# Loading weights, biases and records in earlier stages, and folding small vector stages into their neighbours, in a four-layer graph network

## The diff under test

- The weight of "l0_w1" is loaded among the side loads of the `block_sums` stage before it. So are, in the `block_sums` stage of the layer before ("l1_a"), the relational weight, its root and its bias, into tiles that are allocated earlier.
- `dense` takes a weight that is there already (no load, no wait), and a piece of vector work `first` that VectorE does at its start. For "l2_w" that piece holds the copies of the records, the share and index work, and the clearing of the odd accumulator; their own stages are gone, and so is the load stage.
- `aggregate_kinds` loads the weights and biases of "l2_qkv" and adds the two accumulators at its end. `batch_norm` loads the weight of "l3_w".

```diff
--- before.py
+++ after.py
@@ -155,6 +155,7 @@
         self.block = sb("dst_block", [1, T], I32)
         columns = sb("dst_columns", [P, 4 * T], F32)
         self.record = columns[:, 0:EC * 4].rearrange("p (t c) -> p t c", c=4)
+        self.columns = columns
         self.other, self.low, self.kind, self.key = (columns[:, i * T:(i + 1) * T] for i in range(4))
         self.other = self.other.bitcast(I32)
         self.records = dram("dst_records", [P * T + P * EC, 4], F32)
@@ -823,7 +824,7 @@
         act.activation(self.y[:, :], self.a[:, :], ACT.Sqrt).then_inc(self.rooted, 1)
 
 
-def dense(nc, name, k, src, kc, nout, weight_loads, outs, finish=None, stores=(), ring=NB // DB):
+def dense(nc, name, k, src, kc, nout, weight_loads, outs, finish=None, stores=(), ring=NB // DB, first=None):
 
 
 
@@ -831,7 +832,7 @@
         f = Phase(nc, ctx, name)
         if finish is not None:
             finish.place(f)
-        w = f.sb("w", [P, kc, nout])
+        w, loads = (f.sb("w", [P, kc, nout]), ()) if callable(weight_loads) else (weight_loads, ())
         rows_t = f.sb("rows_t", [P, DB, kc, P])
         turn = [f.ps(f"turn{s}", [P, kc, P]) for s in range(2)]
         banks = 4 if nout <= 512 else 2
@@ -839,7 +840,8 @@
         stored = [f.sem(f"stored{r}") for r in range(ring)]
         loaded, turned, turned_copied, product, copied = (f.sem(n) for n in (
             "loaded", "turned", "turned_copied", "product", "copied"))
-        loads = weight_loads(w)
+        if callable(weight_loads):
+            loads = weight_loads(w)
 
         @block.sync
         def _(sp):
@@ -878,7 +880,8 @@
 
         @block.tensor
         def _(pe):
-            pe.wait_ge(loaded, 16 * len(loads))
+            if loads:
+                pe.wait_ge(loaded, 16 * len(loads))
 
             def product_of(it, j):
                 pe.wait_ge(turned_copied, it * DB + j + 1)
@@ -903,6 +906,8 @@
         @block.vector
         def _(dve):
             dve.sem_inc(copied, DB)
+            if first is not None:
+                first(dve, Chain(dve, f.sem("first")))
             for it in range(NB // DB):
                 if it >= ring:
                     dve.wait_ge(stored[it % ring], 16 * len(stores) * (it // ring))
@@ -1467,7 +1472,7 @@
     return last
 
 
-def aggregate_kinds(nc, name, k, moved, o, index, table, share, accs):
+def aggregate_kinds(nc, name, k, moved, o, index, table, share, accs, loads):
 
 
     with ExitStack() as ctx, nc.Block() as block:
@@ -1487,6 +1492,13 @@
                                "scaled", "tile_done", "added"))
 
         gather_rows(f, block, index, table, rows, H1, landed, tile_done)
+        loaded = f.sem("loaded")
+
+        @block.sync
+        def _(sp):
+            for dst, src in loads:
+                sp.dma_start(dst, src).then_inc(loaded, 16)
+            sp.wait_ge(loaded, 16 * len(loads))
 
         @block.vector
         def _(dve):
@@ -1516,6 +1528,8 @@
                     weigh(it, i)
                     add(it, i - 1)
                 add(it, NQ - 1)
+            dve.wait_ge(added, T + 4)
+            dve.tensor_tensor(accs[0][:, :], accs[0][:, :], accs[1][:, :], ALU.add)
 
         @block.scalar
         def _(act):
@@ -2135,7 +2149,7 @@
         ch.done(dve.scalar_tensor_tensor(of_body(self.out, it), self.left[:, :, :], -BIG, z, ALU.is_equal, ALU.mult))
 
 
-def batch_norm(nc, name, k, prepare, y, gamma, beta, x):
+def batch_norm(nc, name, k, prepare, y, gamma, beta, x, loads):
 
 
     with ExitStack() as ctx, nc.Block() as block:
@@ -2350,12 +2371,14 @@
                 pool.memset(x[:, (NB - 1) * C:NB * C], 0.0).then_inc(tail_zero, 1)
                 to_nodes.columns(pool, BESIDE_STORE, BESIDE_SUMS)
 
+            w1 = f.sb("w1", [P, C // P, CW])
+            loads += whole(A["L0_gnn_W1"])(w1)
             tail_zero = f.sem("tail_zero")
             block_sums(nc, "l0_a1", counts, g, Scaled(root_d, normed), beside=first_beside, filled=g_dram,
                        loads=loads, loads_after=tail_zero)
             with ExitStack() as c:
                 wide = c.enter_context(nc.sbuf_tensor("l0_wide", [P, NB * CW], F32))
-                dense(nc, "l0_w1", k, normed, C // P, CW, whole(A["L0_gnn_W1"]), [(0, CW, None, b1)],
+                dense(nc, "l0_w1", k, normed, C // P, CW, w1, [(0, CW, None, b1)],
                       HiddenNorm(gamma1, beta1, root_d, wide))
                 dense(nc, "l0_w2", k, wide, CW // P, C, whole(A["L0_gnn_W2"]), [(0, C, g, None)])
             block_sums(nc, "l0_a2", counts, g,
@@ -2364,63 +2387,61 @@
 
         clear_semaphores(nc)
 
+        by_kind = NREL * H1
+        l2_w = normed_ctx.enter_context(nc.sbuf_tensor("l2_weight", [P, C // P, by_kind + H1], F32))
+        bias = normed_ctx.enter_context(nc.sbuf_tensor("l2_bias", [P, H1], F32))
+        got = normed_ctx.enter_context(nc.sbuf_tensor("dst_got", [P, T, 4], F32))
+
 
         with ExitStack() as ctx:
             dense(nc, "l1_w", k, normed, C // P, C, whole(A["L1_gnn_W"]), [(0, C, g, None)])
-            got = ctx.enter_context(nc.sbuf_tensor("dst_got", [P, T, 4], F32))
+            wr = A["L2_gnn_rgcn_weight"]
             block_sums(nc, "l1_a", counts, g, ToStream(root_s, x, out=normed), turned=True,
-                       loads=[(got[:, :, :], by_dst.records[0:P * T].rearrange("(p t) c -> p t c", p=P))])
-
-            def take_records(dve, ch):
-                for column, to in enumerate((by_dst.other, by_dst.low, by_dst.kind, by_dst.key)):
-                    dve.tensor_copy(to, got[:, :, column])
-            vector_work(nc, "l1_records", take_records)
+                       loads=[(got[:, :, :], by_dst.records[0:P * T].rearrange("(p t) c -> p t c", p=P)),
+                              (bias[:, :], on_all(A["L2_gnn_rgcn_bias"])),
+                              (l2_w[:, :, by_kind:by_kind + H1], A["L2_gnn_rgcn_root"].rearrange("(k p) n -> p k n", p=P))]
+                       + [(l2_w[:, c, 0:by_kind].rearrange("p (r h) -> p r h", r=NREL),
+                           wr[:, c * P:(c + 1) * P, :].rearrange("r p h -> p r h")) for c in range(C // P)])
 
         clear_semaphores(nc)
 
 
         with ExitStack() as ctx:
             f = Phase(nc, ctx, "l2")
+            free = NB * C + NB * H1
+            qkv_w = both[:, free:free + 4 * C].rearrange("p (o n) -> p o n", o=1)
+            biases = [both[:, free + 4 * C + i * C:free + 5 * C + i * C] for i in range(4)]
+            qkv_loads = [(t, on_all(A[f"L2_gnn_{n}"])) for t, n in zip(biases, ("bq", "bk", "bv", "bskip"))]
+            qkv_loads += [(qkv_w[:, 0, i * C:(i + 1) * C], A[f"L2_gnn_{n}"]) for i, n in enumerate(("wq", "wk", "wv", "wskip"))]
             with normed_ctx, ExitStack() as inner:
                 fi = Phase(nc, inner, "l2r")
                 index = fi.sb("index", [P, T], I32)
                 index_f = fi.sb("index_f", [P, T])
+                h_odd = fi.sb("h_odd", [P, NB * H1])
                 with ExitStack() as dense_part:
-                    fd = Phase(nc, dense_part, "l2d")
-                    xw = fd.sb("xw", [P, RING * DB * NREL * H1])
-                    bias = fd.sb("bias", [P, H1])
+                    xw = Phase(nc, dense_part, "l2d").sb("xw", [P, RING * DB * NREL * H1])
+
                     def kind_rows(dve, ch):
+                        for column, to in enumerate((by_dst.other, by_dst.low, by_dst.kind, by_dst.key)):
+                            dve.tensor_copy(to, got[:, :, column])
                         ch.done(dve.tensor_scalar(share[:, :], share[:, :], 1.0, None, ALU.max))
                         dve.reciprocal(share[:, :], share[:, :])
-
                         ch.done(dve.tensor_copy(index_f[:, :], by_dst.other[:, :]))
                         dve.scalar_tensor_tensor(index[:, :], index_f[:, :], float(NREL), by_dst.kind[:, :],
                                                  ALU.mult, ALU.add)
-                    load(nc, "l2_load", [(bias[:, :], on_all(A["L2_gnn_rgcn_bias"]))], kind_rows)
-                    wr = A["L2_gnn_rgcn_weight"]
-                    by_kind = NREL * H1
-                    dense(nc, "l2_w", k, normed, C // P, by_kind + H1,
-                          lambda w: [(w[:, c, 0:by_kind].rearrange("p (r h) -> p r h", r=NREL),
-                                      wr[:, c * P:(c + 1) * P, :].rearrange("r p h -> p r h")) for c in range(C // P)]
-                          + [(w[:, :, by_kind:by_kind + H1], A["L2_gnn_rgcn_root"].rearrange("(k p) n -> p k n", p=P))],
+                        dve.memset(h_odd[:, :], 0.0)
+                    dense(nc, "l2_w", k, normed, C // P, by_kind + H1, l2_w,
                           [(0, by_kind, xw, None), (by_kind, H1, h, bias)],
-                          stores=[(xw, by_kind, table_r.rearrange("(n r) h -> n (r h)", r=NREL))], ring=RING)
-                h_odd = fi.sb("h_odd", [P, NB * H1])
-                vector_work(nc, "l2_z", lambda dve, ch: dve.memset(h_odd[:, :], 0.0))
```

(21 more changed lines are left out.)

## The computation

```python
def reference(x, src, dst, edge_type_8, ...):
    h = relu(layernorm(x)); x = x + L0(h)   # two gcn convolutions, W1 256->512, W2 512->256
    h = relu(layernorm(x)); x = x + L1(h)   # out = D^-1/2 (A + I)^T D^-1/2 (h @ W.T)
    h = relu(layernorm(x)); x = x + L2(h)   # relational conv, then attention, then batch norm
    h = relu(layernorm(x)); x = x + L3(h)   # h @ W_self + mean over edges of top32(h @ W_neigh)[src]

def L2(h):
    xw = einsum('nd,rdh->rnh', h, rgcn_weight)          # 8 kinds of edge, 256 -> 128
    m = xw[edge_type, src] / max(cnt[dst * 8 + edge_type], 1)
    h = segment_sum(m, dst) + h @ rgcn_root + rgcn_bias
    q, k, v = h @ wq + bq, h @ wk + bk, h @ wv + bv      # 4 heads of 64
    alpha = segment_softmax((q[dst] * k[src]).sum(-1) / 8, dst)
    out = segment_sum(alpha * v[src], dst) + h @ wskip + bskip
    y = bn_gamma * (out - mean) * rsqrt(var + eps) + bn_beta
    return where(y >= 0, y, 0.01 * y)
```

## Baseline

| what | value |
|---|---|
| time, median of 3 | 3872.82 us (3872.0 to 3876.27) |
| profiled execution, its own time | 3869.64 us |
| span of its profile | 3867.9 us |
| busy: PE / DVE / POOL / ACT | 2618.2 (68%) / 2433.8 (63%) / 1763.8 (46%) / 1121.5 (29%) us |
| DMA | 406.03 MB, mean 105 GB/s |
| "l1_a", from 1700 to 1829 us | PE busy 116.45 of 129 us, granted clock 0.97, DMA share 0.49 |
| "l2_w", from 1842 to 1964 us | PE busy 106.84 of 122 us, granted clock 0.95 |
| aggregation by kind, from 1966 to 2513 us | PE busy 418.67, POOL 407.97 of 547 us |
| vector work between "l1_a" and "l2_w" | copies of the records 0.53 and 1.39 us, share 0.27 and 1.40, index 0.31 and 0.59 |

### Its profile

One profiled execution on the slowest core, in us unless ns is written; L12 is line 12 of the kernel. 1 busy time (PEld: TensorE's weight loads), 2 busy tenths in 40 slices (PEclk: granted clock), 3 DMA queues, 4 the chain that ended last, 5 costly groups with the idle time before them and its releaser, 6 DMA issues. The chain is left out here.

```text
span 3867.9 us, 47820 instructions
## 1 busy us (share of the span) xinstructions
PE 2618.2 (68%) x14095; PEld 2099.1 (54%) x14096; DVE 2433.8 (63%) x5444; ACT 1121.5 (29%) x2440; POOL 1763.8 (46%) x1669
## 2 busy tenths in 40 slices
PE   6988492663099588687978777754555676573487
PEld 6976492432076377576467766723434555351166
DVE  7779997799122527544345555556557887897832
ACT  1331251630154245254001111001113334551054
POOL 0778876777673530000047777617774553000000
PEclk9996555555589889889965666578877888896689
DMA  0010000000852023063221111349987998530043
GB/s 21 1 34 0 1 1 35 8 3 2 283 174 72 6 86 128 12 148 83 94 87 51 51 51 51 46 140 301 308 284 231 309 301 245 176 116 6 0 136 118
DMA packets 327094, 406.03 MB, mean 105 GB/s; under 512 B 141162, under 2 KB 275735, under 8 KB 326818
## 3 DMA queue, kind: packets, MB, share of 16 engines
q1 hardware_dynamic: 253938, 264.88, 21.2%
q0 software_dynamic: 72720, 138.03, 12.7%
q10 hardware_dynamic: 288, 1.38, 0.1%
HBM read 275.24 MB, written 107.65 MB: 99 GB/s over the span
## 5 line engine op out<-in xcount | busy, mean ns | idle before, releaser
L947 POOL DMA_INDIRECT l_a_rows<-table_r,l2r_index x416 | 408.0, 981 | 661.0 <-PEq L1529 534.6
L1276 PE MATMUL l_a_sum<-l_a_parts,l_a_count 128*128 128x512 f32 x2500 | 587.1, 398 | 159.0 <-DVE l_a_parts L1287 104.5
L1276 PEld LDWEIGHTS l_a_sum<-l_a_parts,l_a_count 128*128 128x128 f32 x2500 | 481.7, 193 | 264.6 <-DVE l_a_parts L1287 104.7
L528 POOL DMA_INDIRECT pair_records<-pair_record,slot_p x400 | 451.9, 1130 | 227.1 <-issue 120.8
L528 POOL DMA_INDIRECT dst_records<-dst_columns,slot_d x400 | 403.2, 1008 | 197.8 <-issue 121.4
L1244 ACT CAST l_a_count<-l_a_slab 128x640 fp32r<-128x640 uint16 x500 | 361.0, 728 | 261.0 <-PE l_a_sum L1276 192.4
L889 PE MATMUL l_w_prod<-l_w_w,l_w_rows_t 128*128 128x512 f32 (+2 forms) x800 | 286.6, 502 | 70.3 <-DVE l_w_z L924 47.7
L947 POOL DMA_INDIRECT l_sc_rows<-table_kv,dst_columns x224 | 227.1, 1014 | 157.1 <-DVEq L1603 89.1
L1653 POOL DMA_INDIRECT l_scb_rows<-table_kv,dst_columns x192 | 199.0, 1037 | 159.6 <-DMA edge_v<-l_scb_rows 99.5
L889 PEld LDWEIGHTS l_w_prod<-l_w_w,l_w_rows_t 128*128 128x128 f32 x800 | 146.2, 200 | 168.9 <-issue 133.1
L1548 PE MATMUL l_a_sum<-l_a_rows,l_a_sel 128*128 128x128 f32 x832 | 182.9, 390 | 74.5 <-DVE x_and_g L972 73.5
(11 more groups left out here) (496 smaller groups left out, 5960.8 us busy)
## 6 DMA issues: line engine op xcount, KB each, us to landing
l_a_slab<-adj_dram SPq DMA_DIRECT2D x75, 800.0 KB, 4.4
edge_v<-l_sc_rows SPq DMA_DIRECT2D x56, 512.0 KB, 5.4
l_both_values<-edge_v SPq DMA_DIRECT2D x56, 512.0 KB, 7.0
edge_v<-l_scb_rows SPq DMA_DIRECT2D x48, 512.0 KB, 9.2
l_mix_rows<-edge_v SPq DMA_DIRECT2D x48, 512.0 KB, 4.8
adj_dram<-adj SPq DMA_DIRECT2D x5, 4000.0 KB, 34.4
table_r<-l2d_xw SPq DMA_DIRECT2D x5, 2560.0 KB, 7.8
l_a_rows<-table_r,l2r_index POOLq DMA_INDIRECT x416, 2.5
```

Source lines behind the costliest of these rows:

```text
L528: pool.indirect_dma_start(self.records, bass.IndirectOffsetOnAxis(ap=self.slot_i[:, t:t + 1], axis=0), self.record[:, t], None).then_inc(s ...
L947: pool.indirect_dma_start(rows[:, t % BODY, 0:width], None, table, bass.IndirectOffsetOnAxis(ap=index[:, t:t + 1], axis=0))\
L1276: last = pe.matmul(bank[j % banks][:, 0:2 * C], count[:, n % CH, b], parts[:, at:at + 2 * C], start=(c == 0 and b == 0), stop=(c == chunks ...
```

## Expected

The prediction took the kernel as bound by stages with barriers, where every engine waits for the slowest. Border savings of 12.4, 3.3, 9.3 and 7.3 us sum to 32.3, less 1 or 2 us for traffic: 3841 us, range 3830 to 3853.

## Timing with the edit

Change in run time: -0.76%.

The kernel after takes 3843.71 us (median of 4, 3841.81 to 3846.64), the kernel before 3874.32 us in the same runs (median of 4, 3872.0 to 3876.27). The ratio is 0.9924, 95% interval 0.9911 to 0.9936: 30.6 us faster by the medians, and 24.8 to 34.5 us by the interval.

A forecast was written before the change was run, and what follows sets the result against it.

The forecast's parts named there:

- the five borders: The changed borders between stages, where every engine waits for the slowest; what leaves a border leaves the time, 32.3 us in sum.
- The border into the stage by kind: Into "l2_w": with the weight there, TensorE starts about 0.6 us after the barrier, near 1829.5, not 1841.91; 12.4 us gone.
- The moved vector work costs nothing: Start of "l2_w": some 7.5 us of vector work just fits ahead of VectorE's first copy, 7.9 us after TensorE's start.
- The clearing stage: Before the aggregation by kind: the 2.73 us clearing and its barrier go, 3.3 us gone.
- The border into q, k, v: Into "l2_qkv": the addition stays at 3.49 us, but TensorE no longer waits for two rounds of loads; about 9.3 us gone.
- The two weights: First and last layer: loads of 4.0 and about 3.3 us, first issue to last landing, leave the borders; 7.3 us gone.
- The extra traffic among the transposed slabs: In the layer before ("l1_a"): 1.2 MB more traffic, with DMA half idle, costs at most 1 or 2 us.
- The strongest case against the forecast: In "l1_a": plain loads hold up the transposed slabs, TensorE starves by over 30 us, 3875 us total; chance of slower 0.02.
- A shorter pause spares part of the slow restart: After each border TensorE's first products take about 0.85 us against 0.43; may spare some in the first layer, 3 us at most.

## Review

### Why the prediction was right

The forecast was 3841 us, 32.3 us less for the borders and 1 or 2 us back; measured were 3843.7 us, 30.6 us less. The direction, the size and the place were right. Some steps were not, and part of the closeness is luck: the five borders gave 32.6 us against the forecast's 32.3 only because one gave 0.9 us too little and the others 1.2 too much, and what stands against the gain came from elsewhere than forecast.

**The main cause.** The kernel is a chain of stages with barriers, and the time fell because five borders in it got shorter: TensorE and GpSimd no longer wait there for weight loads and for small vector stages. At the borders and in the stage by kind the two traces differ by 33.7 us: 11.5 into the dense stage by kind, 9.9 into the one of q, k, v, 4.2 and 3.4 at the weights of the first and the last layer, 3.7 before the gathers, 1.1 within the stage by kind. With the early loads alone the kernel saved 22.5 us by the ratio (interval 16 to 29) and 25.6 by the medians, with the vector work moved alone 8.1 us (4.7 to 12) and 10.1. So the loads are the larger part. The relational weight and root alone, put back at the start of their stage, made its border 6.2 us longer.

**The border into the stage by kind: forecast 12.4 us, measured 11.5 us.** The step said that TensorE would start 0.6 us after the barrier. It started 1.52 us after the last vector work, since a stage that clears semaphores stands between the two layers and has a barrier of its own. A small miss.

**The moved vector work costs nothing: right in the cost, not quite in the reason.** The forecast set 7.5 us of vector work against the 7.9 us after which VectorE's first eviction came, so that the work would just fit ahead of the first product. It took until 7.76 us after TensorE's start, but the first product was done after 6.8 us, as TensorE's restart was shorter than before. So VectorE came 0.9 us late, and what hid that was the second accumulator bank, which the step had left out. The room was small: with three more clearings (10.4 us) TensorE stood still for 8.5 us, so the slack was 1.9 us, and the way to the first gather grew by 11.3 us.

**The clearing stage: forecast 3.3 us, measured 3.67 us. The border into q, k, v: forecast 9.3 us, measured 9.86 us.** In the first the barrier behind the clearing was put at 0.6 us, and the first gather came 0.94 us after the clearing's end. In the second the way from the addition to TensorE shrank by 9.1 us (9.41 to 0.31), and the barrier of 0.8 us ahead of the addition, which the step had left out, went as well. **The two weights: forecast 7.3 us, measured 4.20 + 3.37 = 7.57 us.** The Trainium skill, "DMA: Bandwidth & Descriptors", section "Anatomy of one DMA — SWDGE (gpsimd) path", gives a fixed cost of about 2.0 us for a DMA on that path beside bytes at 436 GB/s, which is an estimate of 2.6 us for 256 KB and 3.2 us for 512 KB. These loads come from SyncE and not by that path, and took 2.7 us (W_self) and 2.9 us (W_neigh) for 256 KB, near the estimate, and 4.0 us for 512 KB, above it. In the trace of the kernel before, 128 KB (wq, the first of its round) landed after 2.0 us, half the time of 512 KB for a quarter of the bytes, so even a small weight was worth moving.

**The extra traffic among the transposed slabs: forecast 1 or 2 us of loss, measured none.** The stage took 184.7 us with and without it, TensorE busy for 160.3 us in both. The strongest case against the forecast, slabs held up until TensorE starves for 30 us, did not come about: one transposition took 8.4 us to issue, in place of at most 5.0, and ScalarE, which reads the slabs, waited for them for 0.4 us in the whole stage, in place of 0.6.

**A shorter pause spares part of the slow restart, 3 us at most in the first layer: 0.3 us there, and next to nothing over all.** In the first layer, with 2.89 us of idle TensorE in place of 7.09, the transpositions ran fast, but the products after them still ran at half rate, and the first eviction came 4.59 us after the start, in place of 4.89: this is the term that was mis-sized. In the stage by kind (13.95 us idle in place of 25.46) the first twelve matmuls took 5.67 us in place of 6.73. In the stage of q, k, v (4.31 us idle in place of 14.17) the half rate even lasted longer: the second product's four matmuls took 2.45 us in place of 1.88. In the last layer the first eviction came 4.94 us after the start, in place of 4.43; in three other kernels with the same early weight it came after 4.32 to 4.41 us, so that difference is scatter. Together next to nothing. The Trainium skill, "TensorE: Matmul & The Clock Gate", Part 1, says that "the default state is throttled, and activity releases the throttle". The traces agree: in the kernel after, the granted clock was 0.78 in the 9.5 us from the start of the stage by kind and 1.00 in the 92 us behind.

**The rest.** Between the 33.7 us of the borders and the 27.9 us by which the two spans differ stand 5.8 us, 3.3 us of them from q, k, v to the last norm. The stage that scores and mixes there took between 338.9 and 346.7 us in six kernels with the same work in it, one execution of each; in the kernel before it took 342.8, in the kernel after 346.7, and in the one that differs from it by three more clearings far ahead, 339.5 us. So this difference is not shown to be the change's, and it is of the size of the scatter. Whether a microsecond or two of it are the price of the change stays open.

### What to carry to other kernels

In a kernel of stages with barriers, read each border as a distance, from the last work of one stage to the first of the next, and sum them. Where a stage issues its own load and TensorE waits for it, the border pays the whole way from issue to landing, for a small load too (here 4.2 us at the 512 KB weight of the first layer, 3.4 us at the two of 256 KB of the last). The load can go into an earlier stage whose DMA queue has room, if there is memory to hold it. Small vector work can stand at the head of the next stage, but only as long as the first result that it delays is not yet there: measure that slack, and put what exceeds it elsewhere.

### What the runs showed of the hardware

- TensorE's slow restart came after a pause of 2.9 us as well as after one of 25 us. It had been busy at granted clock 1.00 ahead of the pause of 2.89 us into the first layer's dense stage. The four transpositions behind it took 0.63 us, at granted clock 1.00, where after a pause of 7.09 us they took 1.11 us, at 0.50. The products behind them then ran at 0.85 us each in place of 0.43, at granted clock 0.52: the clock fell from 2.4 to 1.2 GHz only after work had started again.
- A stall within a stage cost more than its length. After 8.51 us of waiting for a bank, the next twelve matmuls took 6.64 us in place of 4.04, so the stall cost 11.1 us.
- 1.2 MB of plain loads, issued in the midst of DMA transpositions by the same queue, made neither the transpositions' stage nor TensorE's share of it longer (184.7 us and 160.3 us with them, 184.6 to 184.7 and 160.3 without).
